# Third attention: all sixteen plain dimensions of the scores are added by TensorE, without VectorE's pairwise sums

### What is the reference?

```python
cq = h_t @ Wc + bc
q = (cq @ Wcq + bcq).reshape(b, s, H, DH)           # H = 16 heads, DH = 16 plain dimensions
qr = _rope((cq @ Wqr + bqr).reshape(b, s, H, DRH))  # DRH = 8 rotated dimensions
q = jnp.concatenate([q, qr], axis=-1)
ckv = h_t @ Wckv + bckv
k = (ckv @ Wck + bck).reshape(b, s, H, DH)
kr = _rope((h_t @ Wkr + bkr).reshape(b, s, H, DRH))
k = jnp.concatenate([k, kr], axis=-1)
v = (ckv @ Wv + bv).reshape(b, s, H, DH)
scores = jnp.einsum('bsid,bsjd->bsij', q, k) * SCALER   # 16 x 16 scores of each token
attn = jax.nn.softmax(scores, axis=-1)
out = jnp.einsum('bsij,bsjd->bsid', attn, v).reshape(b, s, DKQV)
return out @ Wo + bo
```

### What does the change do?

`add_some` and its semaphore go, with its four places in the schedule. TensorE multiplies eight slices of the second half of the products by the identity, where it took six and waited for the sum before the last two of them.

```diff
-PAIRED = 2
@@ schedule
-                ("first_products", 0), ("turn_x", 1), ("x_split", 1), ("other_products", 0), ("latents", 1), ("some", 0),
-                ("project", 1), ("rotate", 1), ("bias_residual", 1), ("first_products", 1), ("prepare", 0), ("other_products", 1), ("some", 1),
+                ("first_products", 0), ("turn_x", 1), ("x_split", 1), ("other_products", 0), ("latents", 1),
+                ("project", 1), ("rotate", 1), ("bias_residual", 1), ("first_products", 1), ("prepare", 0), ("other_products", 1),
...
-                ("values", 1), ("prepare", 1), ("rotate", 2), ("first_products", 2), ("other_products", 2), ("some", 2), ("gather", 0), ("project", 3),
-                ("rotate", 3), ("first_products", 3), ("other_products", 3), ("some", 3), ("scores", 2), ("out", 0), ("scores", 3),
+                ("values", 1), ("prepare", 1), ("rotate", 2), ("first_products", 2), ("other_products", 2), ("gather", 0), ("project", 3),
+                ("rotate", 3), ("first_products", 3), ("other_products", 3), ("scores", 2), ("out", 0), ("scores", 3),
@@ TensorE, scores(n)
                 pe.wait_ge(score_made, 2 * n + k + 1)
-                for d in range(CHUNK) if k == 0 else range(CHUNK - PAIRED):
-                    if k == 1 and d == CHUNK - 2 * PAIRED:
-                        pe.wait_ge(paired, n + 1)
+                for d in range(CHUNK):
                     last = pe.matmul(bank, consts["ident"], score_prod[:, (2 * n + k) % SCORE_RING, d], start=k == 0 and d == 0, stop=False,
                                      skip_group_check=True)
                 last.then_inc(score_used, 1)
@@ VectorE
-        def add_some(n):
-            dve.wait_ge(score_made, 2 * n + 2)
-            slot = score_prod[:, (2 * n + 1) % SCORE_RING]
-            first = slot[:, CHUNK - 2 * PAIRED:CHUNK - PAIRED]
-            dve.tensor_tensor(first, first, slot[:, CHUNK - PAIRED:], ALU.add).then_inc(paired, 1)
```

More of the change, by code:

```diff
@@ L1762, in token_stage @@
     turned_parts, rotated_ready, rope_used = m_.sem("turned_parts"), m_.sem("rotated_ready"), m_.sem("rope_used")
-    score_made, score_used, paired = m_.sem("score_made"), m_.sem("score_used"), m_.sem("paired")
+    score_made, score_used = m_.sem("score_made"), m_.sem("score_used")
     rope_made, rope_ready = m_.sem("rope_made"), m_.sem("rope_ready")
@@ L2051, in vector @@
         return {"x_split": x_split, "latents": latents, "rotate": rotate, "first_products": first_products,
-                "other_products": other_products, "some": add_some, "prepare": prepare, "shift": shift, "weigh": weigh,
+                "other_products": other_products, "prepare": prepare, "shift": shift, "weigh": weigh,
                 "first_weighted": first_weighted, "other_weighted": other_weighted, "gather": values_lo, "measure": measure, "normalise": normalise}
```

### Where does the old version spend its time?

How to read it: one execution, slowest core, us unless ns; L and a number is a source line. 1 busy time by engine, 2 the same in 40 slices (tenths; PEclk the granted TensorE clock), 3 DMA queues, 4 the chain that set the end, 5 groups by cost and what they waited for, 6 DMA issues and landing times.

```text
span 583.5 us, 9259 instructions; the slowest of 8 cores (576.6 to 583.5 us)
## 1 busy us (share of the span) xinstructions
PE 484.3 (83%) x3426; PEld 412.6 (71%) x3426; DVE 428.1 (73%) x777; ACT 300.2 (51%) x541; POOL 178.0 (31%) x167
## 2 busy tenths in 40 slices
PE   2889999879999987897786769797597778998894
PEld 1789999878789975675585648686587644555793
DVE  3587999888558878999557987699856775764543
ACT  2475655536447846797567711020233357667531
POOL 0122130966304472344233368066003200000101
PEclk9999999989999998897878877899699789999998
DMA  8566540000002130231021200010000110200001
GB/s 208 184 163 211 158 122 15 15 15 16 15 0 69 35 100 1 78 86 65 0 59 62 69 32 27 0 56 27 1 25 22 56 27 1 83 1 0 1 1 38
DMA packets 12428, 31.23 MB, mean 54 GB/s; under 512 B 2400, under 2 KB 4832, under 8 KB 12000
## 3 DMA queue, kind: packets, MB, share of 16 engines
q1 hardware_dynamic: 10560, 25.27, 14.8%
q0 software_dynamic: 1536, 4.72, 2.5%
q10 hardware_dynamic: 288, 0.66, 0.5%
HBM read 27.75 MB, written 2.88 MB: 53 GB/s over the span
## 4 chain that ended last, share of the span: by engine, by line
PE 49%; DVE 24%; ACT 14%; issue 9%; DMA 2%; POOL 1%; DVEq 0%; ACTq 0%; POOLq 0%
PE banks L867 6%; PE banks L2355 4%; DVE all_lut_buffers L581 4%; ACT a_probs L1553 3%; PE banks L885 3%; PE banks L2272 3%; PE banks L1468 3%; PE banks L2333 3%; PE banks L2386 3%; PE banks L1852 3%; PE banks L1416 2%; PE banks L1440 2%; PE banks L1389 2%; PE banks L1875 2%; DVE all_shared L1973 2%
## 5 line engine op out<-in xcount | busy, mean ns | idle before, releaser
L602 POOL TENSOR_SCALAR all_lut_bit<-all_lut_buffers 128x384 uint8<-128x384 bf16 (+1 forms) x36 | 44.5, 1235 | 111.8 <-DVE all_lut_buffers L581 77.1
L559 ACT ACTIVATE all_lut_buffers<-all_lut_low_bit,all_lut,all_lut_steps 128x384 f32<-128x384 bf16 x96 | 66.4, 704 | 13.1 <-DVE all_lut_buffers L581 13.1
L581 DVE COPY_PREDICATED all_lut_buffers<-all_lut_bit,all_lut_buffers 128x384 f32<-128x384 uint8 x84 | 61.3, 730 | 1.2
L727 POOL TENSOR_TENSOR all_rstd<-all_mean_var,all_eps 128x2 f32<-128x2 f32 x16 | 3.1, 195 | 188.7 <-DVE all_mean_var L717 183.8
L1553 ACT ACTIVATE a_probs<-banks 128x1024 f32<-128x1024 f32 (+1 forms) x48 | 45.8, 955 | 16.5 <-PE banks L1440 13.1
L1636 DVE TENSOR_REDUCE a_q_pad<-banks 128x4 f32<-128x1024 f32 x32 | 38.6, 1220 | 14.3 <-PE banks L1416 14.2
L867 PE MATMUL banks<-all_xT,f_act 128*128 128x256 f32 x280 | 46.6, 299 | 2.2 <-DVE all_xT L777 2.2
L867 PE MATMUL banks<-all_xT,f_mul 128*128 128x256 f32 x280 | 44.3, 290 | 0.0
L867 PEld LDWEIGHTS banks<-all_xT,f_act 128*128 128x128 f32 x280 | 39.7, 202 | 3.5 <-DVE all_xT L777 3.3
L885 PE MATMUL banks<-f_down,f_h 128*128 128x256 f32 (+2 forms) x184 | 31.9, 303 | 11.5 <-DVE f_h L939 11.5
L1416 PE MATMUL banks<-a_kT,a_qT 128*128 128x512 f32 x96 | 36.6, 455 | 4.0 <-DVE a_q_pad L1634 3.6
(11 more groups left out here) (228 smaller groups left out, 1240.5 us busy)
## 6 DMA issues: line engine op xcount, KB each, us to landing
all_shared<-in_a_q SPq DMA_DIRECT2D x4, 512.0 KB, 11.2
a__26112_54<-in_a_out SPq DMA_DIRECT2D x3, 512.0 KB, 13.0
all_shared<-in_f_act SPq DMA_DIRECT2D x1, 1024.0 KB, 8.1
all_shared<-in_f_mul SPq DMA_DIRECT2D x1, 1024.0 KB, 10.4
all_shared<-in_f_down SPq DMA_DIRECT2D x1, 1024.0 KB, 14.4
a__26112_54<-in_f_act SPq DMA_DIRECT2D x2, 512.0 KB, 8.2
a__26112_54<-in_f_mul SPq DMA_DIRECT2D x2, 512.0 KB, 7.4
a__26112_54<-in_f_down SPq DMA_DIRECT2D x2, 512.0 KB, 5.2
```

Source lines behind the costliest of these rows:

```text
L559: self.nc.scalar.activation(self.leaf(c, v), self.low_bit[:, c % 2], ACT.Identity, scale=self.steps[:, v:v + 1], bias=self.lut[:, 2 * v:2 ...
L581: dve.copy_predicated(to, self.bit[:, c % 2, 3 - bit], of).then_inc(self.merged, 1)
L602: pool.tensor_scalar(to, of, self.THRESHOLDS[k], None, ALU.is_ge).then_inc(self.compared, 1)
```

### What were the times without the change?

| | |
|---|---|
| time, median of 3 runs | 600.83 us (582.06 to 604.69) |
| the profiled execution's own time | 585.23 us |
| its span, slowest core | 583.5 us |
| TensorE busy | 484.3 us, 83% of the span |
| VectorE busy | 428.1 us, 73% |
| ScalarE busy | 300.2 us, 51% |
| GpSimd busy | 178.0 us, 31% |
| chain that ended last | TensorE 49%, VectorE 24%, ScalarE 14% |

### Did it help?

Change in run time: +0.71%.

| | before | after |
|---|---|---|
| time, median | 583.57 us (7 runs) | 587.27 us (7 runs) |
| ratio | | 1.0071, 95% interval 1.0039 to 1.0103 |
| the profiled execution's own time, and its span | 585.23, 583.5 us | 584.58, 582.8 us |
| the same two kernels, compared a second time | 583.90 us (29 runs) | 585.34 us (10 runs), 1.0032 (1.0012 to 1.0052) |

The kernel became slower, by 0.3 to 0.7%. Two of the three times of before known at the prediction, 600.83 and 604.69 us, and one time of after, 613.12 us, were of executions with a lower clock on part of the chip; the ratio leaves them out, so it is not the quotient of the medians, and the level near 602 us was not that of an ordinary run.

The account below looks back on a forecast made before the run. TensorE was taken to set the stage's pace, VectorE being late only at tile 3. TensorE's added 3.5 us less 2.3 us of lateness gave 1.2 us: 600.83 + 1.2 = 602 us, range 583 to 606 us.

Parts of the forecast that it names:

- outside the stage nothing changes: Code behind the changed attention stage: only moves later with the scores of tile 3, by 1.2 us, its own duration unchanged.
- the sum of the stage: Whole stage: TensorE's added 3.5 us against VectorE's 2.3 us of lateness, scores of tile 3 1.2 us later.
- Two more multiplications: TensorE, each tile's scores: four added records at 0.22 us each, 0.9 us a tile, 3.5 us for the stage.
- VectorE's first two additions are free: Tiles 0 and 1: these additions lie in time when VectorE waits for TensorE anyway, so removing them gives nothing.
- The last two give back no more than VectorE's lateness: Tiles 2 and 3: removing additions of 2.14 and 2.98 us gains at most VectorE's 2.3 us lateness at tile 3.
- without a gap: TensorE from the values of tile 0 to the scores of tile 3, complete at 404.84 us: no waiting anywhere between.
- The level, 602 us: Whole kernel's forecast time: 600.83 us before plus 1.2 us from the stage.
- The way to slower: Sixteen added TensorE records run at the slow pace after idle, nothing given back: 6 to 8 us, 608 us.

### Why was the prediction wrong?

**The cause.** The change made the kernel slower by 0.71% (interval 0.39 to 1.03%) in one comparison and 0.32% (0.12 to 0.52%) in another, in which the mean core lost 1.3 us. In the traces this comes from two places. The stage itself lost 0.58 us: TensorE's added multiplications, less what VectorE gave back. The unchanged code behind the stage lost 1.17 us (156.94 and 157.28 us in two traces for 156.06 and 155.82 us), because the stage now ends at another point relative to the changes of TensorE's granted clock.

The last return to 2.4 GHz ahead of the stage's end lies 8.3 to 8.7 us ahead of it on 12 of 16 cores before and 2 of 16 after, and 6.5 to 7.3 us ahead on 3 of 16 before and 11 of 16 after. In the first group the code behind takes 155.4 to 156.0 us on all cores but one, in the second 156.6 to 158.6 us on all; the four cores between have 156.6 to 157.0 us. In the second group a stretch at 1.2 GHz falls on matmuls 20 to 22 us behind the stage, which take up to 1.2 us longer (2.59 for 1.41 us). This place makes 0.47 us of the mean loss; low stretches 40 to 60 us and 60 to 90 us behind the stage, on more cores than before, make 0.38 and 0.48 us, and 0.17 us are won between.

That the point in time is what matters was shown by 1.67 us of idle VectorE work at the end of the stage. Put into the kernel before, it drove the unchanged code from 155.94 to 157.54 us, and the mean core of the timed runs lost 3.35 us. Put into the changed kernel, it brought this code back to 156.07 us in the one execution that was traced. The same work moved it up in one kernel and down in the other, so it is not the work itself.

The Trainium skill, "TensorE: Matmul & The Clock Gate", section "What's actually happening", says that the gate's activity window is free-running and doesn't start anew with a kernel. The traces fit that, though no row shows the window itself: in one execution of the kernel before, the last return to 2.4 GHz lies 8.7 us ahead of the stage's end on core 0 and 7.3 us on core 3, which run the same code, and the code behind takes 155.5 and 156.7 us.

**The step that failed: "outside the stage nothing changes".** The forecast was 1.2 us, no change that counts, all of it in the stage. The larger part of the loss in the traces, 1.17 of 1.75 us, lay outside. The mean core's 1.3 us in the timed runs comes near the forecast by luck.

**Mis-sized: the sum of the stage, 1.2 us forecast, 0.58 us measured.** Its parts:

- Two more multiplications cost 0.9 us for each tile: measured 0.86 us (7.07 for 6.21 us). Right.
- VectorE's first two additions are free, so the stretch to the scores of tile 1 grows by TensorE's 1.8 us: it grew by 1.70 us, and with the additions gone and TensorE's work unchanged it stayed at 26.86 us for 26.75. Right.
- The last two give back no more than VectorE's lateness, 2.3 us (2.29 to 2.35 us on all 16 cores before): with the additions gone alone, the stretch from the scores of tile 1 to those of tile 3 lost 2.25 us. Right in size, but in part by luck: from the start of tile 2's scores on it lost 2.59 us, and 0.34 us went to the clock ahead of that.
- This stretch was then to change by 1.8 - 2.3 = -0.5 us, and it changed by -1.25 us. From the start of tile 2's scores to the maximum of tile 3 it was -0.87 us (18.99 for 19.86 us). TensorE had been said to go without a gap, but before it had waited some 0.3 us at tile 2 for GpSimd's rotated products (done at 393.58 us, taken up at 393.63); after, these are there 1.0 us ahead. So the time from the start of tile 2's scores to the output projection behind them grew by 0.57 us (8.55 for 7.98 us), not 0.86; with the additions gone and TensorE's work unchanged it was 7.69 us. The other -0.37 us lies ahead of tile 2's scores, in code that is the same in both (16.72 for 17.09 us), and is the clock's: on 5 of 16 cores after, no low stretch falls there (15.9 us instead of 17.0), and a double one (18.1 to 18.3 us) falls on 1 instead of 3.

**The level, 602 us.** It stood on the 600.83 us of three runs; seven runs have a median of 583.57 us, and the time after is 587.27 us.

**The way to slower.** The way named for a longer time was the added records running at the slow pace after an idle spell. They did not: the scores of tiles 1 and 3 have 0.22 us for each record, as before, and those of tile 0, part of which runs at 1.2 GHz in both kernels, took 8.69 us for 7.85 us in the mean of the cores, no more than 0.9 us longer. The clock took its part elsewhere, in matmuls that the change does not touch.

**What stays open.** The first comparison has the slowest core at 585.1 us in the mean of its runs, the second at 583.7; no execution of the first kind with 587 us was traced, so where its slowest core lost the rest is not known. And the shorter tail of the changed kernel with the idle work does not show in its timed runs, whose mean core is 3.0 us over the kernel before timed beside it (the changed kernel alone: 1.28 us).

### What carries over to other kernels?

Removing work from an engine that is late at one point was worth about as much as it was late there: four additions that took 7.8 us in all (1.02 + 1.63 + 2.14 + 2.98 on one core) were worth 2.1 us of the stage, and the work that replaced them, given to the engine that sets the pace, took 2.7 us back (83.56 for 80.88 us). Before moving work, read from the idle time before the consumer which of the two is late, tile by tile; here the first two tiles could only lose. When the expected gain or loss is about one microsecond, cut the traces of all cores at fixed instructions and compare the stretches behind the change too, since a shift in time alone can move unchanged code by more than the change itself.

### What did the runs show of the hardware?

The unchanged code behind the stage does not scatter evenly: in the two kernels' traces it took 155.4 to 156.0 us or 156.6 to 158.6 us, and nothing between (single cores of the variants have 155.0, 156.3 and 159.5 us). With 1.66 us of idle VectorE work at the end of the stage the mean core of the kernel before lost 3.35 us.

VectorE's four additions, all of 128x512 elements in SBUF, took 1.02, 1.63, 2.14 and 2.98 us on core 1 in the trace before; the second took 0.69 to 2.85 us from core to core. GpSimd was at work on the rotated products during all four, so that alone does not tell them apart; what made the last ones slow was not tried. The other way it shows: GpSimd's addition for tile 2 (L2087, 128x1024) takes 2.68 to 2.69 us in the traces with VectorE's additions beside it and 2.35 to 2.37 us in those without them.
